# Moving gather tiles between three engines of a graph layer: column tiles every 7 and 24 slots in layer one, every 8 in layers two and three

## The chip, the cores and the metric

The kernel runs on one core of one Trainium2 chip. The metric is the time of one execution on the device in microseconds (us); lower is better. The core's engines run their own instruction streams and meet through semaphores: TensorE (PE, with its weight loads as PEld), VectorE (DVE), ScalarE (ACT), GpSimd (POOL) and SyncE (SP). A "q" behind an engine's name (DVEq) is its sequencer, which also runs the register work.

## The reference

Three relational graph layers over 6250 nodes of 128 features and 106250 edges of 8 types, then a residual and a layer norm:

```python
def _rgcn_layer(x, src, dst, edge_type, W, W_root, b):
    out = x @ W_root + b
    x_src = x[src]
    for r in range(R):                       # R = 8
        mask = (edge_type == r).astype(x.dtype)
        agg = segment_sum(x_src * mask[:, None], dst, num_segments=n)
        cnt = segment_sum(mask, dst, num_segments=n)
        out = out + (agg / maximum(cnt, 1.0)[:, None]) @ W[r]
    return out
...
h = x
for i in range(3):
    h = _rgcn_layer(h, src, dst, edge_type, Ws[i], W_roots[i], bs[i])
    if i < 2: h = relu(h)
return layernorm(x + h)
```

The edges are sorted by `dst`.

## The kernel before

**Tiles and slots.** The edges are cut into 832 tiles of 128. Four tiles make a slot, so each layer has 208 slots, numbered q = 0 to 207. For each slot the rows `x[src]` of its 512 edges lie in `ring`, a buffer in SBUF of 26 slots. VectorE builds for each tile a 128x128 one-hot of edge against (type, node in a window), weighted with one over the count (`onehot`, L725). TensorE multiplies the two (`ps_a`, L1315, the "sums" of the slot). ScalarE copies the result to `sums` (L1043). Once for two slots, behind every odd slot, TensorE applies the eight type matrices (`ps_o`, 16 matmuls, L1331), and VectorE adds the eight windows of 16 nodes to `out_t` (L737), whose places it first loads into registers (`base_k`).

**Four ways to fetch a tile's rows.** `OWNERS` names who fills a tile's place in the ring.

- GpSimd takes every tile that nobody else has, with one indirect gather from the table in HBM for each (L503). It runs ahead as far as the ring lets it.
- SyncE takes 13 tiles in each layer, with 128 small transfers each.
- ScalarE and VectorE take "column tiles". The layer's input also lies in SBUF transposed, as `h_t` with one column for each node. The engine loads 16 source numbers into registers at a time (`TENSOR_LOAD`, then six register instructions, L327) and copies 16 columns one by one into `act_cols` (L1014) or `dve_cols` (L752). When 128 are there, TensorE turns them (L1292 or L1328) and the engine lands the tile in the ring (L1020, L799, L758).

How many slots the engine spreads one tile's 128 copies over is what the change sets:

```python
COLUMNS = {"act": (GT - 2, (6, 5)), "dve": (GT - 3, (16, 9))}   # L41: (layer one, layers two and three)
...
    while steps:                                # column_tiles(who, kind)
        first = len(found) * steps
        at = [first + k for k in range(steps)]  # the slots in which it copies
        use = at[-1] + (USE_1 if who == "dve" and kind == 0 else USE)
        if use >= NQ - 1: break
        found.append((use * GT + t, at))        # the tile whose rows these are
...
    return range(-(-k * P // len(at)), -(-(k + 1) * P // len(at)))   # columns of the k-th slot
```

A new load of source numbers stands wherever a column's number is a multiple of 16 (`READS`). Column tiles follow one another without a pause, from slot 0 to about slot 195.

**The order of work** is written out by hand, slot by slot, on each engine.

- VectorE, slot q: in layer one `oh_cell` for slot q+13 (L595) first; then the loads of `base_k`, if q is even; then the four one-hots of slot q+2, with the four additions for slot q-2 between them; if q is odd, a wait for the last addition; then its columns.
- ScalarE, slot q: it copies the sums of slot q+1 (L1043); in layer one it copies the turned one-hots of slot q+12 (`oh_cell_t`, L1029); then its columns. With the first of these it also gives the one-hot's buffer back to VectorE.
- TensorE, slot q: sums of slot q+1, type matrices if q is odd, finished columns; in layer one also the count look-up (`ps_w`, L1267) and the turn of `oh_cell` (`ps_r`, L1250) for slots 11 and 12 ahead.

Layer one alone looks up the edge counts, so `oh_cell`, `oh_cell_t`, L1250 and L1267 are in it only. Between layers the result goes through TensorE, is written to the table in HBM, and GpSimd waits for that before its first gather of the next layer.

Of the kernel before, what the change touches and what calls it, by code (L numbers as in the profile page):

```python
# [25 lines left out]
GT = 4  # L26
# [11 lines left out]
LOADS = 8  # L38
READS = {"act": 16, "dve": 16}
SYNC_TILES = (13, 13)  # L40
COLUMNS = {"act": (GT - 2, (6, 5)), "dve": (GT - 3, (16, 9))}  # L41
TURN, LAND, USE = 2, 4, 8
TURN_1, LAND_1, USE_1 = 4, 6, 10
WIN = 16
# [27 lines left out]
def column_tiles(who, kind):  # L72

    t, (steps,) = COLUMNS[who][0], COLUMNS[who][1][kind:kind + 1]
    found = []
    while steps:
        first = len(found) * steps
        at = [first + k for k in range(steps)]
        use = at[-1] + (USE_1 if who == "dve" and kind == 0 else USE)
        if use >= NQ - 1:  # L80
            break
        found.append((use * GT + t, at))
    return found
# [7 lines left out]
def owners(kind):  # L91

    at = spread(16, NQ - 14, SYNC_TILES[1]) if kind else [14, 24] + spread(G + 2, NQ - 20, SYNC_TILES[0] - 2)
    owned = {q * GT + GT - 1: "sync" for q in at}
    for who in COLUMNS:
        owned.update({tile: who for tile, _ in column_tiles(who, kind)})
# [1338 lines left out]
```

## Time and profile before

| what | us |
|---|---|
| median of 3 runs (lowest to highest) | 3057.33 (3052.76 to 3058.47) |
| the profiled execution: time | 3045.59 |
| its span | 3043.8 |
| busy: POOL, PE, ACT, DVE | 2185.3, 2033.8, 1940.1, 1609.0 |

The profiled execution lies 11.7 us under the median. Its span is read as three layers with a pause of GpSimd between them. Busy time leaves out register work, so an engine that loads source numbers seems idle.

### The profile page before, as it was taken

The page shows a single profiled execution, that of the slowest core. Times are in us where ns is not written, and L with a number is a line of the kernel's source. Part 1 is how long each engine was busy: PE and PEld are TensorE (multiplying, and loading weights), DVE is VectorE, ACT ScalarE, POOL GpSimd, SP SyncE. Part 2 cuts the span into 40 slices and gives each one's busy share as a digit, 9 for nine tenths or more (in the row PEclk, how much of TensorE's full clock was granted, in tenths as well). Part 3 has the DMA queues.
Part 4 walks back from the last instruction along what each step waited for, and adds up shares of the span by engine and source line. Part 5 has one row for each costly group of instructions (what it writes and reads, how often), then busy time and mean ns, then how long its engine had stood idle before and what let it go on. Part 6 is the DMA issues. An engine that isn't in the chain of part 4 may idle for free. (4 is left out here: it accounts for less than half of the span.)

```text
span 3043.8 us, 95159 instructions
## 1 busy us (share of the span) xinstructions
PE 2033.8 (67%) x12811; PEld 1842.8 (61%) x12811; DVE 1609.0 (53%) x13025; ACT 1940.1 (64%) x15303; POOL 2185.3 (72%) x2305
## 2 busy tenths in 40 slices
PE   7777777777777766666656665656666566565656
PEld 5666666666766745556555555555565565565556
DVE  6555555555555445555555555544555555555554
ACT  2276666677667567666666666626666666666653
POOL 6777777777777067777777777757777777777773
PEclk9688888788788878777787788778777877778778
DMA  3222222222222032222222222232222222222232
GB/s 104 52 56 56 55 56 56 55 56 55 56 55 55 9 95 55 56 56 56 56 56 55 55 56 56 56 82 59 56 55 56 56 55 55 56 56 55 55 97 67
DMA packets 113491, 178.05 MB, mean 58 GB/s; under 512 B 43047, under 2 KB 73154, under 8 KB 112866
## 3 DMA queue, kind: packets, MB, share of 16 engines
q0 software_dynamic: 73280, 150.22, 19.0%
q1 hardware_dynamic: 39252, 21.65, 2.5%
q14 instruction: 506, 4.15, 0.4%
q8 instruction: 119, 1.95, 0.3%
q10 hardware_dynamic: 334, 0.09, 0.0%
HBM read 162.19 MB, written 9.60 MB: 56 GB/s over the span
## 5 line engine op out<-in xcount | busy, mean ns | idle before, releaser
L503 POOL DMA_INDIRECT ring<-node_table,src_t x1516 | 1435.5, 947 | 567.8 <-issue 337.2
L1014 ACT COPY act_cols<-h_t 128x1 f32 x14208 | 1449.3, 188 | 556.8 <-issue 553.4
L1315 PE MATMUL ps_a<-onehot,ring 128*128 128x128 f32 x4992 | 866.9, 327 | 873.1 <-DMA ring<-node_table,src_t 518.6
L1315 PEld LDWEIGHTS ps_a<-onehot,ring 128*128 128x128 f32 x4992 | 746.6, 229 | 961.4 <-DMA ring<-node_table,src_t 544.2
L725 DVE TENSOR_SCALAR onehot<-iota,key,weight 128x128 f32<-128x128 f32 x2496 | 850.0, 355 | 468.4 <-DVEq L312 467.4
L503 POOL DMA_INDIRECT ring<-in_x,src_t x774 | 746.7, 965 | 247.5 <-issue 187.9
L752 DVE COPY dve_cols<-h_t 128x1 f32 x7168 | 520.2, 145 | 736.2 <-issue 696.3
L1331 PE MATMUL ps_o<-sums,w_rel 128*128 128x128 f32 x4944 | 874.2, 352 | 29.3 <-PEq L312 28.7
L1331 PEld LDWEIGHTS ps_o<-sums,w_rel 128*128 128x128 f32 x4944 | 853.7, 268 | 35.2 <-issue 34.9
L1043 ACT COPY sums<-ps_a 128x512 f32<-128x512 f32 x624 | 360.7, 578 | 263.5 <-ACTq L312 259.7
L737 DVE TENSOR_TENSOR out_t<-out_t,ps_o 128x16 f32 x2496 | 424.7, 170 | 26.9 <-DVEq L312 25.5
L1029 ACT CAST oh_cell_t<-ps_r 64x512 bf16<-64x512 f32 x202 | 116.5, 577 | 127.4 <-ACTq L312 127.0
L595 DVE TENSOR_TENSOR oh_cell<-cell_t,iota_bf 128x256 bf16<-128x256 bf16 x208 | 59.7, 288 | 123.3 <-DVEq L312 117.7
L1267 PE MATMUL ps_w<-count_parts,oh_cell_t 64*128 x832 | 82.0, 171 | 34.7 <-PEq L312 29.6
L1267 PEld LDWEIGHTS ps_w<-count_parts,oh_cell_t 64*128 64x128 bf16 x832 | 54.1, 94 | 80.2 <-issue 63.1
L1250 PE MATMUL ps_r<-ident_bf,oh_cell 128*64 128x128 bf16 x808 | 93.3, 241 | 6.5 <-PEq L312 6.2
L1250 PEld LDWEIGHTS ps_r<-ident_bf,oh_cell 128*64 128x64 bf16 x808 | 65.7, 146 | 11.2 <-issue 6.9
L1195 PE MATMUL ps_r<-h_t,w_root 128*128 128x512 f32 (+1 forms) x78 | 52.2, 787 | 24.6 <-PEq L312 23.9
L956 ACT ACTIVATE out_t<-ps_r,bias 128x512 f32<-128x512 f32 (+1 forms) x39 | 25.8, 662 | 42.3 <-ACTq L312 42.3
L1195 PEld LDWEIGHTS ps_r<-h_t,w_root 128*128 128x128 f32 x78 | 16.6, 252 | 45.2 <-issue 45.2
L977 ACT COPY h_t<-ps_r 128x512 f32<-128x512 f32 (+1 forms) x13 | 7.3, 560 | 44.7 <-ACTq L312 44.7
L644 DVE TENSOR_TENSOR count_cell<-cell_t,iota_bf 128x1024 bf16<-128x1024 bf16 x52 | 35.6, 684 | 0.0
(157 smaller groups left out, 653.2 us busy)
## 6 DMA issues: line engine op xcount, KB each, us to landing
ring<-node_table SPq DMA_DIRECT2D x3328, 0.5 KB
ring<-in_x SPq DMA_DIRECT2D x1664, 0.5 KB
ring<-node_table,src_t POOLq DMA_INDIRECT x1516
ring<-in_x,src_t POOLq DMA_INDIRECT x774
node_table<-ring SPq DMA_DIRECT2D x24, 256.0 KB
out_rows<-ring SPq DMA_DIRECT2D x12, 256.0 KB
act_row_idx<-in_src ACTq DMA_DIRECT2D x111, 0.5 KB
w_rel<-in_L_gnn_Ws SPq DMA_DIRECT2D x3, 512.0 KB
```

Source lines behind the costliest of these rows:

```text
L503: nc.gpsimd.indirect_dma_start(out=ring[:, q % G, t, :], out_offset=None, in_=source, in_offset=bass.IndirectOffsetOnAxis(ap=src_t[:, q * ...
L725: ins = nc.vector.tensor_scalar(onehot[:, b, t, :], iota_1[:, :], key[:, col:col + 1], weight[:, col:col + 1], ALU.is_equal, ALU.mult)
L737: nc.vector.tensor_tensor(here, here, ps_o[b][:, at:at + WIN], ALU.add).then_inc(added, 1)
L752: ins = nc.vector.tensor_copy(dve_cols[:, b, e:e + 1], sources[e % reads])
L1014: ins = nc.scalar.copy(act_cols[:, b, e:e + 1], sources[e % reads])
L1029: nc.scalar.copy(oh_cell_t[:, b, :], bank[0:CELLS, :]).then_inc(turned_full[b], 1)
L1043: nc.scalar.copy(sums[:, b, :, at:at + GT, :].rearrange("p r t w -> p t r w"), ps_a[a][:, :].rearrange("p (t r w) -> p t r w", r=R, t=GT))\
L1195: nc.tensor.matmul(ps_r[b][:, 0:block_cols(n)], w_root[:, :], h_t[:, n * BLK:n * BLK + block_cols(n)], start=True, stop=True).then_inc(r_f ...
L1250: ins = nc.tensor.matmul(bank[0:CELLS, t * P:(t + 1) * P], oh_cell[:, b, :, t], ident_bf[:, :], start=True, stop=True)
L1267: ins = nc.tensor.matmul(ps_w[r][:, at:at + NEAR * PARTS], oh_cell_t[:, b, t * P:(t + 1) * P], count_parts[:, bass.ds(bucket[t], NEAR), :] ...
L1315: ins = nc.tensor.matmul(ps_a[b][:, t * KEYS:(t + 1) * KEYS], ring[:, q % G, t, :], onehot[:, b, t, :], start=True, stop=True)
L1331: ins = nc.tensor.matmul(ps_o[b][:, 0:PAIR * WIN], w_rel[:, r, :], sums[:, b, r, :, :].rearrange("p t w -> p (t w)"), start=(r == 0), stop ...
```

## The change

Two numbers for each engine, in the table that sets how many slots a column tile is spread over:

```diff
-COLUMNS = {"act": (GT - 2, (6, 5)), "dve": (GT - 3, (16, 9))}
+COLUMNS = {"act": (GT - 2, (7, 5)), "dve": (GT - 3, (24, 8))}
```

| tiles filled by | layer one, before | now | layers two and three, each, before | now |
|---|---|---|---|---|
| ScalarE | 33 | 28 | 39 | 39 |
| VectorE | 12 | 8 | 22 | 24 |
| SyncE | 13 | 13 | 13 | 13 |
| GpSimd | 774 | 783 | 758 | 756 |

What stands on VectorE in layers two and three, in an odd slot and the even slot behind it, from the columns on. Before, the load of source numbers stands among the copies, at another place in each slot of a tile, and one slot in nine has none:

```order
L752 COPY dve_cols<-h_t 128x1 x7
L315 TENSOR_LOAD dve_row_idx
L327 ISA x6
L752 COPY dve_cols<-h_t 128x1 x8
L315 TENSOR_LOAD base_k
L782 ISA x3
...
L752 COPY dve_cols<-h_t 128x1 x8
L315 TENSOR_LOAD dve_row_idx
L327 ISA x6
L752 COPY dve_cols<-h_t 128x1 x6
```

Now, with the left out one-hots and additions (L725, L737) in the same place:

```order
L315 TENSOR_LOAD dve_row_idx
L327 ISA x6
L752 COPY dve_cols<-h_t 128x1 x16
L315 TENSOR_LOAD base_k
L782 ISA x3
...
L315 TENSOR_LOAD dve_row_idx
L327 ISA x6
L752 COPY dve_cols<-h_t 128x1 x16
```

Each slot now has 16 copies, where it had 14 or 15, and one load, which stands ahead of all of them.

On ScalarE in layer one, two slots of a tile before:

```order
L1029 CAST oh_cell_t<-ps_r 64x512
L315 TENSOR_LOAD act_row_idx
L327 ISA x6
L1014 COPY act_cols<-h_t 128x1 x16
L315 TENSOR_LOAD act_row_idx
L327 ISA x6
L1014 COPY act_cols<-h_t 128x1 x6
L1043 COPY sums<-ps_a 128x4x8x16
L1029 CAST oh_cell_t<-ps_r 64x512
L1014 COPY act_cols<-h_t 128x1 x10
L315 TENSOR_LOAD act_row_idx
L327 ISA x6
```

and now:

```order
L1029 CAST oh_cell_t<-ps_r 64x512
L315 TENSOR_LOAD act_row_idx
L327 ISA x6
L1014 COPY act_cols<-h_t 128x1 x16
L315 TENSOR_LOAD act_row_idx
L327 ISA x6
L1014 COPY act_cols<-h_t 128x1 x3
L1043 COPY sums<-ps_a 128x4x8x16
L1029 CAST oh_cell_t<-ps_r 64x512
L1014 COPY act_cols<-h_t 128x1 x13
L315 TENSOR_LOAD act_row_idx
L327 ISA x6
```

A slot has 18 or 19 copies, where it had 21 or 22; a tile's eight loads spread over seven slots and not six.

## Rows read from the trace of the kernel before

**Rows 1.** The page, part one: busy time, share of the span, instructions of each engine

```profile
PE 2033.8 (67%) x12811; PEld 1842.8 (61%) x12811; DVE 1609.0 (53%) x13025; ACT 1940.1 (64%) x15303; POOL 2185.3 (72%) x2305
```

**Rows 2.** Timeline of POOL: start, us, instruction, count, idle before; ends of layers one, two

```profile
997.00 0.94 POOL L503 DMA_INDIRECT ring<-in_x,src_t  x1 [0.30 <-issue]
1078.19 0.94 POOL L503 DMA_INDIRECT ring<-node_table,src_t  x1 [80.25 <-POOLq L312]
...
2024.13 0.94 POOL L503 DMA_INDIRECT ring<-node_table,src_t  x1 [0.30 <-issue]
2025.38 0.94 POOL L503 DMA_INDIRECT ring<-node_table,src_t  x1 [0.31 <-issue]
```

**Rows 3.** Timeline of PE: sums of slots 198, 206, 207; last sums of layers two, three

```profile
1027.27 1.15 PE L1315 MATMUL ps_a<-onehot,ring 128*128 128x128 f32 x8 [0.22 <-PEq L312]
...
1052.24 1.15 PE L1315 MATMUL ps_a<-onehot,ring 128*128 128x128 f32 x8 [1.25 <-PEq L312]
1056.75 1.11 PE L1315 MATMUL ps_a<-onehot,ring 128*128 128x128 f32 x8
...
2029.32 1.16 PE L1315 MATMUL ps_a<-onehot,ring 128*128 128x128 f32 x8 [1.69 <-DMA ring<-node_table,src_t]
...
3003.93 1.16 PE L1315 MATMUL ps_a<-onehot,ring 128*128 128x128 f32 x8
```

**Rows 4.** Waits of PE, 160 to 1010 us and 1110 to 2000: us, times, longest

```profile
PE ps_a L1315 <- DMA ring<-in_x: 2.5, 2, 1.3
...
PE ps_a L1315 <- DMA ring<-node_table,src_t: 248.6, 105, 4.5
```

**Rows 5.** Groups by line, 160 to 1010 us: busy, mean ns, idle before

```profile
L1014 ACT COPY act_cols<-h_t 128x1 f32 x4041 | 412.0, 188 | 143.6 <-issue 141.7
L1029 ACT CAST oh_cell_t<-ps_r 64x512 bf16<-64x512 f32 x189 | 109.1, 577 | 109.9 <-ACTq L312 109.6
...
L752 DVE COPY dve_cols<-h_t 128x1 f32 x1520 | 111.0, 145 | 182.6 <-issue 166.0 <-DVEq L312 4.6 <-DVE weight L712 0.8
L595 DVE TENSOR_TENSOR oh_cell<-cell_t,iota_bf 128x256 bf16<-128x256 bf16 x190 | 54.8, 288 | 107.3 <-DVEq L312 104.4 <-ACTq L1027 2.7
```

**Rows 6.** Timeline of PE and DVE, one round of two slots late in layer one

```profile
1012.88 2.61 PE L1331 MATMUL ps_o<-sums,w_rel 128*128 128x128 f32 x16
...
1015.72 0.45 PE L1250 MATMUL ps_r<-ident_bf,oh_cell 128*64 128x128 bf16 x4
...
1016.44 0.29 DVE L595 TENSOR_TENSOR oh_cell<-cell_t,iota_bf 128x256 bf16<-128x256 bf16 x1 [3.84 <-DVEq L312]
...
1018.14 0.35 DVE L725 TENSOR_SCALAR onehot<-iota,key,weight 128x128 f32<-128x128 f32 x1 [1.41 <-DVEq L312]
...
1019.93 1.15 PE L1315 MATMUL ps_a<-onehot,ring 128*128 128x128 f32 x8 [1.67 <-PEq L312]
```

**Rows 7.** Timeline of DVE: first one-hots in slots 0, 2, 32, layer two; 0, layer three

```profile
1102.68 1.11 DVE L725 TENSOR_SCALAR onehot<-iota,key,weight 128x128 f32<-128x128 f32 x4 [22.69 <-DVEq L312]
...
1109.66 0.35 DVE L725 TENSOR_SCALAR onehot<-iota,key,weight 128x128 f32<-128x128 f32 x1 [0.83 <-DVEq L312]
...
1240.20 0.47 DVE L725 TENSOR_SCALAR onehot<-iota,key,weight 128x128 f32<-128x128 f32 x1 [0.98 <-DVEq L312]
...
2075.72 1.27 DVE L725 TENSOR_SCALAR onehot<-iota,key,weight 128x128 f32<-128x128 f32 x4 [21.57 <-DVEq L312]
```

**Rows 8.** Timeline of DVE, slots 28 and 29 of layer two, first one-hots and columns

```profile
1221.72 0.35 DVE L725 TENSOR_SCALAR onehot<-iota,key,weight 128x128 f32<-128x128 f32 x1 [0.76 <-DVEq L312]
...
1224.75 0.88 DVE L752 COPY dve_cols<-h_t 128x1 f32 x13 [1.50 <-issue]
1225.55 0.34 DVE L725 TENSOR_SCALAR onehot<-iota,key,weight 128x128 f32<-128x128 f32 x1
...
1229.07 0.76 DVE L752 COPY dve_cols<-h_t 128x1 f32 x11 [1.67 <-issue]
1230.71 0.35 DVE L725 TENSOR_SCALAR onehot<-iota,key,weight 128x128 f32<-128x128 f32 x1 [0.88 <-DVEq L312]
```

**Rows 9.** Timeline of DVE, an even slot of layer one, load ahead of all copies

```profile
712.34 0.35 DVE L725 TENSOR_SCALAR onehot<-iota,key,weight 128x128 f32<-128x128 f32 x1 [1.06 <-DVEq L312]
...
715.34 0.77 DVE L752 COPY dve_cols<-h_t 128x1 f32 x8 [1.56 <-issue]
```

**Rows 10.** Groups by line, 1110 to 2000 us (197 slots): VectorE's columns

```profile
L752 DVE COPY dve_cols<-h_t 128x1 f32 x2787 | 202.0, 145 | 273.1 <-issue 261.4
```

## The prediction

> **What bounds the kernel now.** The page's first part comes first [rows 1]: GpSimd is busy for 72% of the span and VectorE, with 53%, least of the four. That is an average over three layers, so I read next where GpSimd stops in each layer and where TensorE's sums stop. In layer one the last gather starts at 997.00 us [rows 2] and the last sums at 1056.75 [rows 3], 59.75 us later: GpSimd doesn't set the end of layer one. In layer two the two starts are 2025.38 and 2029.32, 3.94 us apart [rows 2, 3]: there it does. The waits agree [rows 4]. In the body of layer one TensorE's sums wait 2.5 us for gathered rows in all, in that of layer two 248.6 us. Gathers start 1.25 us apart [rows 2].
>
> So layer one has another limit. Between 160 and 1010 us it takes 850 us for 189 slots, by the count of `oh_cell_t` copies [rows 5], or 4.50 us for a slot. Three rounds come close to that. ScalarE waits only ahead of `oh_cell_t`, 109.9 us, so its own work is (850 - 109.9)/189 = 3.92 us a slot. VectorE waits mostly ahead of `oh_cell`, 107.3 us, so its own is 3.93. The third round has no columns in it: type matrices, turn, `oh_cell`, load of the windows' places, one-hots, sums, and the type matrices again. One such round runs from 1012.88 to the end of the sums at 1021.08 [rows 6], 8.20 us for two slots, or 4.10. Three rounds of nearly one length wait for each other in turn, and 4.50 comes out.
>
> Layers two and three run at GpSimd's pace: 758 gathers of 1.25 us over 208 slots make 4.55 us a slot. VectorE is close behind. Early in layer two it has rows in plenty and doesn't wait at all: from slot 2's one-hots at 1109.66 to slot 32's at 1240.20 it takes 4.35 us a slot [rows 7]. Its margin is 0.20 us.
>
> **Layer one, ScalarE.** A tile costs ScalarE its 128 copies with the loads between: (412.0 + 143.6) us over 4041/128 = 31.6 tiles, 17.6 us [rows 5]. Over seven slots and not six it weighs 2.51 us a slot for 2.93. ScalarE's own round falls by 0.42 to 3.50.
>
> **Layer one, VectorE.** A tile costs (111.0 + 182.6)/11.9 = 24.7 us [rows 5], 1.03 us a slot over 24 for 1.54 over 16. Its round falls from 3.93 to 3.42.
>
> The round without columns stays at 4.10 and is then the longest. The pace can't fall below it, and needn't fall at all, if that round sets it already. I take the middle, 4.30 us for 4.50: with 190 slots that have columns, -38 us. The bounds are 0 and GpSimd's end. It now has nine more gathers, 997.00 + 9 x 1.25 = 1008.2 for the last, and with layer two's 3.94 us behind it the last sums can't start before 1012.2, so the gain ends at 44.6. The nine gathers cost nothing themselves, since 59.75 us cover them; were the cover gone, 11.2 us. Nine fewer turns on TensorE, landings and fetches of source numbers come with it, and none is waited for now.
>
> For the same nine gathers the Trainium skill has a rule that speaks against the change ("Perfetto Trace Analysis", section "Identifying the Most-Contended Engine"): the engine with the highest occupancy is the bottleneck and is to be worked on first. By that rule GpSimd, with its 72%, sets the time, and layer one gets 11.2 us longer. The trace disagrees in layer one, by the 59.75 us.
>
> **Layers two and three, VectorE.** Two gathers fewer would take 2.5 us from each layer, if GpSimd still set the pace. But VectorE now copies 16 columns a slot, with one load ahead of all. I price a pair of slots from rows that have the same pieces.
>
> - Even slot: from the first one-hot to the first copy behind a load that stands first, 712.34 to 715.34, 3.00 us [rows 9]. From the first of 13 copies to the next one-hot it is 0.80 us [rows 8], 0.061 a copy, so 16 take 0.98. Sum 3.98 us; the slot with the load behind one copy took 1225.55 - 1221.72 = 3.83.
> - Odd slot: 1230.71 - 1225.55 = 5.16 us with a load and 14 copies [rows 8]. Two copies more, at up to 0.061 each, make it 5.25 at most, since the load of the windows' places covers a part.
>
> Together 9.23 us, 4.62 a slot. That is the lower bound, with nothing for a tile's first slot, its landing, or odd stops. The upper bound prices the load by VectorE's idle time. Over 197 slots it is now 273.1/197 = 1.39 us a slot [rows 10]. With the load first it would be 1.56 in even slots [rows 9] and in odd ones 1.67 plus the 0.28 of the three copies that still ran under it [rows 8], 1.95; the mean, 1.76, is 0.37 more. With 1.8 copies more at 0.061, 4.35 becomes 4.83. I take 4.75: between the two, above the middle, since the lower sum leaves pieces out. VectorE is then slower than GpSimd's 4.54 and sets these layers.
>
> What stands behind it: layer two's slots 0 and 1 take 6.98 us [rows 7], 7.2 with their added copies. 190 more slots of 4.75 put slot 192's first one-hot at 1102.68 + 7.2 + 902.5 = 2012.4. Sums follow a first one-hot by 1.79 us [rows 6]. From there 13 slots with almost no columns remain. Layer one's last nine take 29.5 us [rows 3], the first of them still with columns; 13 make some 39. The last sums start at 2053 and not at 2029.32: +24 us. Layer three, from 2075.72, comes to 3026 for 3003.93 [rows 3, 7]: +22. At 4.62 it would be about nothing, at 4.83 +39 and +38. The sharp point is 4.61 us: up to there GpSimd still ends last, at 2.5 us less for a layer. ScalarE isn't touched here, and TensorE, which only waits less for rows and more for one-hots, pays nothing.
>
> **The sum.** -38 + 24 + 22 = +8 us. Against the profiled execution's 3045.59 that is 3053.6; the median of the runs lies 11.7 us above that execution, so I expect 3065. About 0.2%, 6 us, is what a measurement of this kernel can tell from no change.
>
> **The rivals** (times on the median's scale).
>
> - VectorE's slot stays at or under 4.61 us, because the loads hide behind the additions and stops are few. GpSimd sets layers two and three, -5 us in all, and layer one's gain stays: -43, 3014. For it: the bare pieces come to 4.62. Against it: VectorE's measured 4.35 already holds stops that bare pieces lack. Chance 0.22.
> - Layer one doesn't get faster, because the round without columns sets it. Then +46 alone, 3103. For it: rounds like that of [rows 6] are on PE and DVE only, with no copy in them. Against it: it is 0.40 us under the pace. It decides from a pace of about 4.47. Chance 0.17.
> - The most-occupied engine sets every layer: nine gathers more and four fewer, 5 x 1.25 = +6, 3063.5. Against it: layer one's 59.75 us. It is the rule of the page named above. Chance 0.05.
> - Both bounds at once, either way (4.83 with no gain in layer one, or 4.65 with 44 us): 0.06, half to each side.
>
> **Chances and range.** The forecast has 0.50. Its own range is 3042 to 3088, from 4.68 to 4.80 us a slot and -30 to -44 us in layer one. Because two large terms nearly cancel, it falls on all sides: 0.25 slower, 0.13 within 0.2%, 0.12 faster. With the rivals: slower 0.25 + 0.17 + 0.02 + 0.03 = 0.47, same 0.13 + 0.03 = 0.16, faster 0.12 + 0.22 + 0.03 = 0.37. From 3012 to 3104 the range holds the forecast, most of the first rival and most of the second, a little over 8 in 10.
>
> **What the profile after would show.** In layer one: last gather near 1008, last sums between 1012 and 1026, a wait for gathered rows at most in the last slots, ScalarE's columns near 2.5 us a slot. In layers two and three: TensorE's waits for gathered rows almost gone, waits for one-hots in their place; VectorE without waits, 4.7 to 4.8 us from slot to slot; the last gather some 25 us ahead of the last sums. Wrong it would be if sums in layers two and three still wait for rows (first rival), or if layer one's last sums stay past 1045 (second). A different place of the load's stop in odd slots, which no row of before shows with the load ahead of all copies, would move the time most: 0.05 us a slot are 19 us over the two layers.

## The result

The changed kernel takes 3038.1 us (median of 5 runs, 3037.55 to 3039.6), the kernel before 3052.76 (5 runs, 3051.66 to 3058.47). The ratio is 0.9947, interval 0.9933 to 0.9962: 0.53% faster. I had forecast 3065 us and slower as the likeliest side. The time lies in the range; the direction is wrong.

**Where the time went.** The profiled execution took 3038.1 us, its span is 3036.3, 7.5 less than before. The other 7.2 of the 14.7 us are the distance of the profiled execution before, 3045.59, from the median of its five runs, and no trace shows where they lie. The starts of GpSimd's gathers and of TensorE's sums split that by layer. First GpSimd, the last gathers of layers one and two and the first ones behind them (start, duration, idle time ahead in brackets), against [rows 2]:

```profile
1011.30 0.94 POOL L503 DMA_INDIRECT ring<-in_x,src_t  x1 [0.30 <-issue]
1037.33 1.02 POOL L503 DMA_INDIRECT ring<-node_table,src_t  x1 [25.09 <-POOLq L312]
...
1984.77 0.95 POOL L503 DMA_INDIRECT ring<-node_table,src_t  x1 [0.30 <-issue]
2027.04 0.97 POOL L503 DMA_INDIRECT ring<-node_table,src_t  x1 [41.32 <-POOLq L312]
```

And TensorE's last sums of the three layers, against [rows 3]:

```profile
1008.73 2.08 PE L1315 MATMUL ps_a<-onehot,ring 128*128 128x128 f32 x8 [3.80 <-DMA ring<-in_x,src_t]
1015.64 1.11 PE L1315 MATMUL ps_a<-onehot,ring 128*128 128x128 f32 x8
...
2005.66 1.11 PE L1315 MATMUL ps_a<-onehot,ring 128*128 128x128 f32 x8
...
2995.19 1.11 PE L1315 MATMUL ps_a<-onehot,ring 128*128 128x128 f32 x8
```

| stretch | before | after | forecast | measured |
|---|---|---|---|---|
| layer one, to its last sums | 1056.75 | 1015.64 | -38 | -41.1 |
| layer two, first gather to last sums | 951.1 | 968.3 | +24 | +17.2 |
| layer three, the same | 951.7 | 968.2 | +22 | +16.4 |
| pauses and end | 84.2 | 84.2 | 0 | 0.0 |

In layer one the last sums now start 4.34 us behind the last gather and wait 3.80 us for its rows; before it was 59.75 us. GpSimd ends layer one. In layer two they start 20.89 us behind the last gather, before 3.94: there GpSimd no longer ends it. The limits have changed places.

TensorE's waits say the same, against [rows 4] (total us, times, longest). From 160 to 1010 us:

```profile
PE ps_a L1315 <- PEq L312: 153.0, 108, 2.6
PE ps_a L1315 <- DMA ring<-in_x,src_t: 19.0, 6, 4.1
```

and from 1110 to 2000 us:

```profile
PE ps_a L1315 <- PEq L312: 339.4, 99, 4.8
PE ps_a L1315 <- DVE onehot L725: 3.0, 1, 3.0
```

In layer two the 248.6 us of waiting for gathered rows are gone. In their place TensorE's sequencer waits. The trace doesn't name for what; that it is for one-hots, which VectorE delivers late, fits VectorE's timeline below. In layer one a wait for gathered rows appears.

Groups by line from 160 to 1010 us show the two engines in layer one, against [rows 5] (busy, mean ns, idle before):

```profile
L1014 ACT COPY act_cols<-h_t 128x1 f32 x3553 | 367.8, 190 | 121.4 <-issue 120.9
...
L1043 ACT COPY sums<-ps_a 128x512 f32<-128x512 f32 x203 | 117.6, 579 | 38.3 <-ACTq L312 37.8
L1029 ACT CAST oh_cell_t<-ps_r 64x512 bf16<-64x512 f32 x194 | 112.4, 579 | 126.7 <-ACTq L312 126.7
...
L752 DVE COPY dve_cols<-h_t 128x1 f32 x1013 | 79.6, 146 | 134.1 <-issue 120.4 <-DVEq L312 4.0
```

A tile still costs ScalarE (367.8 + 121.4)/(3553/128) = 17.6 us. Without its waits ahead of `sums` and `oh_cell_t` it needs (850 - 38.3 - 126.7)/194 = 3.53 us a slot; 3.50 was forecast. VectorE's tile costs (79.6 + 134.1)/7.9 = 27.0 us for 24.7, so 1.13 us a slot and not 1.03.

VectorE in layer two, against [rows 7, 8]: the first one-hots, an even and an odd slot in the middle, and slot 192.

```profile
1061.18 1.11 DVE L725 TENSOR_SCALAR onehot<-iota,key,weight 128x128 f32<-128x128 f32 x4 [22.11 <-DVEq L312]
...
1068.01 0.54 DVE L725 TENSOR_SCALAR onehot<-iota,key,weight 128x128 f32<-128x128 f32 x1 [0.75 <-DVEq L312]
...
1304.31 0.34 DVE L725 TENSOR_SCALAR onehot<-iota,key,weight 128x128 f32<-128x128 f32 x1 [0.74 <-DVEq L312]
...
1307.31 1.06 DVE L752 COPY dve_cols<-h_t 128x1 f32 x16 [1.56 <-issue]
1308.29 0.34 DVE L725 TENSOR_SCALAR onehot<-iota,key,weight 128x128 f32<-128x128 f32 x1
...
1311.71 1.06 DVE L752 COPY dve_cols<-h_t 128x1 f32 x16 [1.99 <-issue]
1313.50 0.34 DVE L725 TENSOR_SCALAR onehot<-iota,key,weight 128x128 f32<-128x128 f32 x1 [0.73 <-DVEq L312]
...
1966.85 0.35 DVE L725 TENSOR_SCALAR onehot<-iota,key,weight 128x128 f32<-128x128 f32 x1 [0.73 <-DVEq L312]
```

The even slot takes 1308.29 - 1304.31 = 3.98 us, the odd one 5.21. From slot 2 (1068.01) to slot 192 (1966.85) it is 898.84/190 = 4.73 us a slot, where GpSimd gave 4.55 before. Each load of source numbers is seen as idle time ahead of 16 copies, 1.56 and 1.99 us. The groups by line from 1110 to 2000 us have that idle time in sum, against [rows 10] (busy, mean ns, idle before):

```profile
L725 DVE TENSOR_SCALAR onehot<-iota,key,weight 128x128 f32<-128x128 f32 x773 | 263.2, 356 | 86.5 <-DVEq L312 86.5
L752 DVE COPY dve_cols<-h_t 128x1 f32 x2896 | 193.4, 145 | 327.0 <-issue 326.4
```

773/4 = 193 slots carry 327.0 us of it, 1.69 us a slot for 1.39 before. That is 0.30 us more, for 2896/193 = 15.0 copies a slot against 2787/197 = 14.1. The page alone would not show any of this: VectorE's busy share even falls, from 53% to 52% [rows 1]. Register work isn't counted, and the number of VectorE's tiles is 56 in both kernels: four fewer in layer one, two more in each of the others.

```profile
PE 2033.6 (67%) x12806; PEld 1872.5 (62%) x12806; DVE 1591.9 (52%) x13025; ACT 1889.6 (62%) x14658; POOL 2197.5 (72%) x2310
```

### The profile page after: what moved, and what is told of

Read it like the earlier page. It is cut to its first block and busy times, and to the rows that moved or that the text cites. A ratio compares the mean times of both kernels' runs of the same rounds, so it can differ in the third digit from the quotient of the medians.

```text
span 3036.3 us, 94193 instructions
## 1 busy us (share of the span) xinstructions
PE 2033.6 (67%) x12806; PEld 1872.5 (62%) x12806; DVE 1591.9 (52%) x13025; ACT 1889.6 (62%) x14658; POOL 2197.5 (72%) x2310
## 3 DMA queue, kind: packets, MB, share of 16 engines
q8 instruction: 119, 1.95, 0.3%
## 5 line engine op out<-in xcount | busy, mean ns | idle before, releaser
L1014 ACT COPY act_cols<-h_t 128x1 f32 x13568 | 1391.6, 190 | 553.5 <-issue 551.8
L1315 PEld LDWEIGHTS ps_a<-onehot,ring 128*128 128x128 f32 x4992 | 756.0, 232 | 963.0 <-issue 932.8
L725 DVE TENSOR_SCALAR onehot<-iota,key,weight 128x128 f32<-128x128 f32 x2496 | 849.6, 356 | 357.8 <-DVEq L312 357.8
L503 POOL DMA_INDIRECT ring<-in_x,src_t x783 | 758.1, 968 | 250.5 <-issue 180.9
L752 DVE COPY dve_cols<-h_t 128x1 f32 x7168 | 490.9, 145 | 826.5 <-issue 811.6
L1331 PE MATMUL ps_o<-sums,w_rel 128*128 128x128 f32 x4944 | 901.9, 360 | 9.9 <-PEq L312 9.0
L1331 PEld LDWEIGHTS ps_o<-sums,w_rel 128*128 128x128 f32 x4944 | 884.1, 277 | 12.7 <-issue 12.6
L737 DVE TENSOR_TENSOR out_t<-out_t,ps_o 128x16 f32 x2496 | 427.6, 171 | 23.2 <-DVEq L312 21.7
L1206 PEld LDWEIGHTS ps_a<-count_bkt,count_cell 128*128 128x128 bf16 x208 | 26.0, 148 | 16.0 <-issue 16.0
```

The source lines that it names most:

```text
L503: nc.gpsimd.indirect_dma_start(out=ring[:, q % G, t, :], out_offset=None, in_=source, in_offset=bass.IndirectOffsetOnAxis(ap=src_t[:, q * ...
L725: ins = nc.vector.tensor_scalar(onehot[:, b, t, :], iota_1[:, :], key[:, col:col + 1], weight[:, col:col + 1], ALU.is_equal, ALU.mult)
L737: nc.vector.tensor_tensor(here, here, ps_o[b][:, at:at + WIN], ALU.add).then_inc(added, 1)
L752: ins = nc.vector.tensor_copy(dve_cols[:, b, e:e + 1], sources[e % reads])
L1014: ins = nc.scalar.copy(act_cols[:, b, e:e + 1], sources[e % reads])
L1315: ins = nc.tensor.matmul(ps_a[b][:, t * KEYS:(t + 1) * KEYS], ring[:, q % G, t, :], onehot[:, b, t, :], start=True, stop=True)
```

## The experiments

All times are medians; each ratio is against runs of the kernel before on the same chip. Only numbers of `COLUMNS` change, except in the third experiment.

**E1, layer one's part alone.**

```diff
-COLUMNS = {"act": (GT - 2, (6, 5)), "dve": (GT - 3, (16, 9))}
+COLUMNS = {"act": (GT - 2, (7, 5)), "dve": (GT - 3, (24, 9))}
```

> Layer one's part of the change alone: ScalarE 7 slots, VectorE 24; layers two and three as before (VectorE 9 slots). Two-part theory (layer one gains, layers two and three lose): layer one's last sums start near 1015 us, 3 to 5 us behind GpSimd's last gather, and layers two and three stay at 951 us each from first gather to last sums, so 40 to 48 us under before. Rival, the most occupied engine sets all layers: nine more gathers, 11 us over before. Rival, layers two and three lose nothing by their part: about as fast as the changed kernel, 15 us under before.

Measured: 3002.34 us for 3049.32, ratio 0.9846 (0.9833 to 0.986), 47 us faster.

**E2, the part of layers two and three alone.**

```diff
-COLUMNS = {"act": (GT - 2, (6, 5)), "dve": (GT - 3, (16, 9))}
+COLUMNS = {"act": (GT - 2, (6, 5)), "dve": (GT - 3, (16, 8))}
```

> Layers two and three's part alone: VectorE 8 slots there; layer one as before. Two-part theory: VectorE takes 4.73 us a slot in both layers, the last sums are some 20 us behind the last gather, each layer is 16 to 18 us longer, 30 to 36 us over before. Rival, GpSimd still sets them: two gathers fewer in each, 5 us under before.

Measured: 3082.19 us for 3049.32, ratio 1.0107 (1.0092 to 1.0123), 33 us slower. TensorE's last sums of layers one and two, in E1:

```profile
1013.50 1.16 PE L1315 MATMUL ps_a<-onehot,ring 128*128 128x128 f32 x8 [0.26 <-DMA ring<-in_x,src_t]
...
1986.71 1.16 PE L1315 MATMUL ps_a<-onehot,ring 128*128 128x128 f32 x8 [0.18 <-DMA ring<-node_table,src_t]
```

and in E2:

```profile
1058.22 1.11 PE L1315 MATMUL ps_a<-onehot,ring 128*128 128x128 f32 x8
...
2048.90 1.11 PE L1315 MATMUL ps_a<-onehot,ring 128*128 128x128 f32 x8
```

E1 has the changed kernel's layer one (1013.50 for 1015.64) and, from its first gather at 1035.15, the old length of layer two, 951.6 us. E2 has the old layer one and a layer two of 969.6 us from its first gather at 1079.35. The two effects add: -47 + 33 = -14, and the whole change measured -14.7.

**E5, the same copies with the load behind eight of them.** Is it the number of copies and loads that costs layers two and three their time, or the load's place ahead of all copies? In the eight-slot tiles the slots get 24, 16 (six times) and 8 copies and not 16 each, so that from the second slot on a load stands behind 8 copies. The first slot of a tile then has two loads and the last none. The number of tiles, copies and loads is that of the changed kernel.

```diff
-COLUMNS = {"act": (GT - 2, (6, 5)), "dve": (GT - 3, (16, 9))}
+COLUMNS = {"act": (GT - 2, (7, 5)), "dve": (GT - 3, (24, 8))}
...
-    return range(-(-k * P // len(at)), -(-(k + 1) * P // len(at)))
+    edge = lambda n: -(-n * P // len(at)) + (8 if len(at) == 8 and 0 < n < 8 else 0)
+    return range(edge(k), edge(k + 1))
```

> The changed kernel, but in layers two and three the eight slots of a VectorE tile have 24, 16, 16, 16, 16, 16, 16 and 8 columns, so that from the second slot on a load of source numbers stands behind eight copies and not ahead of all; copies, loads and gathers are the same in number. Theory that the load's place costs the time: even slots fall from 4.0 to about 3.5 us, odd ones stay at 5.2 to 5.3, VectorE's mean is 4.45 to 4.55 us, GpSimd sets layers two and three again, 45 to 52 us under before and 30 to 35 under the changed kernel. Rival, the number of copies and loads costs it, wherever they stand: 4.7 us a slot and the time of the changed kernel, 15 us under before.

Measured: 2997.17 us for 3049.32, ratio 0.9827 (0.9814 to 0.984), 52 us faster. VectorE's timeline: the first one-hots of a tile's last slot and of the next tile's first, then an odd slot and the even one behind it (the new line of code moves each number by one):

```profile
1308.16 0.34 DVE L726 TENSOR_SCALAR onehot<-iota,key,weight 128x128 f32<-128x128 f32 x1
...
1311.30 0.35 DVE L726 TENSOR_SCALAR onehot<-iota,key,weight 128x128 f32<-128x128 f32 x1 [0.99 <-DVEq L313]
...
1317.85 0.34 DVE L726 TENSOR_SCALAR onehot<-iota,key,weight 128x128 f32<-128x128 f32 x1
...
1319.43 0.58 DVE L753 COPY dve_cols<-h_t 128x1 f32 x8
1321.51 0.58 DVE L753 COPY dve_cols<-h_t 128x1 f32 x8 [1.51 <-issue]
1323.07 0.40 DVE L726 TENSOR_SCALAR onehot<-iota,key,weight 128x128 f32<-128x128 f32 x1 [0.98 <-DVEq L313]
...
1324.42 0.57 DVE L753 COPY dve_cols<-h_t 128x1 f32 x8
1326.08 0.58 DVE L753 COPY dve_cols<-h_t 128x1 f32 x8 [1.09 <-issue]
1326.58 0.34 DVE L726 TENSOR_SCALAR onehot<-iota,key,weight 128x128 f32<-128x128 f32 x1
```

The odd slot takes 5.22 us, as in the changed kernel. The even slot takes 1326.58 - 1323.07 = 3.51 us for 3.98: the idle time behind the load is 1.09 us and not 1.56, because, as I read it, the eight copies run while the sequencer loads. In this odd slot nothing is gained. There VectorE first waits for the last addition, and the eight copies that no longer stand at the slot's end leave the load of the windows' places bare, 0.98 us for 0.73. The slot without a load takes 3.14 us and the one with two 6.55, together 9.69; the same two take 1327.44 - 1317.48 = 9.96 in the changed kernel. So of a tile's eight slots the three other even ones bring most, 0.47 us each. From slot 2 (1067.38) to slot 192 (1930.79) VectorE takes 4.54 us a slot, in layer three (2909.16 - 2037.65)/190 = 4.59. Layer two ends with GpSimd again:

```profile
1979.45 0.95 POOL L504 DMA_INDIRECT ring<-node_table,src_t  x1 [0.30 <-issue]
```

```profile
1983.14 1.16 PE L1316 MATMUL ps_a<-onehot,ring 128*128 128x128 f32 x8
```

3.69 us lie between the two, and layer two takes 948.8 us from its first gather at 1034.39, 2.4 less than before: the price of two gathers. In its body VectorE still sets the pace. From 1070 to 1960 us TensorE's sums wait in their queue and hardly for rows:

```profile
PE ps_a L1316 <- PEq L313: 363.4, 132, 4.4
PE ps_a L1316 <- DMA ring<-node_table,src_t: 0.2, 1, 0.2
```

The last slots have almost no columns, and in them VectorE catches up before GpSimd's last gather. So the place of the loads is what made layers two and three longer. The added copies and loads don't lengthen them as long as VectorE stays under some 4.61 us a slot, but they use up its slack, 4.54 and 4.59 us a slot where it needed 4.35 early in layer two before [rows 7]. E5 is the fastest version here. Its 5 us ahead of E1, on the same chip, are just under the 0.2% that can be told.

**E3 and E4, ScalarE alone and VectorE alone in layer one.**

```diff
-COLUMNS = {"act": (GT - 2, (6, 5)), "dve": (GT - 3, (16, 9))}
+COLUMNS = {"act": (GT - 2, (7, 5)), "dve": (GT - 3, (16, 9))}
```

> Of layer one's part ScalarE's alone: 7 slots, VectorE stays at 16; layers two and three as before. Theory that three rounds of one length wait for each other: the pace between slots 24 and 192 falls by about half of what both give (4.50 to some 4.33 us), 20 to 30 us under before. Rival, ScalarE alone holds layer one: the pace goes to 4.16, last sums reach GpSimd's last gather, 40 us under before or more. Rival, VectorE alone: no change.

Measured: 3001.49 us for 3045.56, ratio 0.9852 (0.983 to 0.9873), 44 us faster. The slot comes near the first theory's 4.33 us (4.28, below), the gain is that of its rival.

```diff
-COLUMNS = {"act": (GT - 2, (6, 5)), "dve": (GT - 3, (16, 9))}
+COLUMNS = {"act": (GT - 2, (6, 5)), "dve": (GT - 3, (24, 9))}
```

> Of layer one's part VectorE's alone: 24 slots, ScalarE stays at 6; layers two and three as before. Theory of three rounds of one length: a part of the gain, 10 to 20 us under before, pace some 4.40 us. Rival, ScalarE alone holds layer one: no change that can be told. Rival, VectorE alone: 40 us under before.

Measured: 3044.06 us for 3045.56, ratio 0.9996 (0.9983 to 1.0009), no change.

**E6, ScalarE every eight slots.** Against E1 this gives GpSimd four gathers more in layer one.

```diff
-COLUMNS = {"act": (GT - 2, (6, 5)), "dve": (GT - 3, (16, 9))}
+COLUMNS = {"act": (GT - 2, (8, 5)), "dve": (GT - 3, (24, 9))}
```

> Layer one's part alone, with ScalarE at eight slots and not seven (four more gathers for GpSimd, 787); layers two and three as before. Theory that GpSimd's end is now layer one's limit: its last sums follow its last gather, 5 us later than with seven slots, and so 5 us over that kernel. Rival, ScalarE's and VectorE's rounds still set the end: layer one is shorter by up to 10 us.

Measured: 3009.3 us for 3049.32, ratio 0.9871 (0.9856 to 0.9886), 7 us slower than E1. Its last gather of layer one starts at 1017.67 and its last sums at 1021.65, 8.2 us later than in E1 both, and from 160 to 1010 us TensorE waits for gathered rows:

```profile
PE ps_a L1315 <- DMA ring<-in_x,src_t: 67.0, 29, 3.9
```

From 310 to 692 us none of these waits stands, and the slot is shorter than E1's. The sums of slots 40 and 136 start, in E1 and then in E6 (with one run of the type matrices), at

```profile
308.28 1.15 PE L1315 MATMUL ps_a<-onehot,ring 128*128 128x128 f32 x8 [1.26 <-PEq L312]
...
702.68 1.33 PE L1315 MATMUL ps_a<-onehot,ring 128*128 128x128 f32 x8 [1.87 <-PEq L312]
```

```profile
307.15 1.15 PE L1315 MATMUL ps_a<-onehot,ring 128*128 128x128 f32 x8 [1.32 <-PEq L312]
308.13 1.95 PE L1331 MATMUL ps_o<-sums,w_rel 128*128 128x128 f32 x16
...
692.54 1.15 PE L1315 MATMUL ps_a<-onehot,ring 128*128 128x128 f32 x8 [1.90 <-PEq L312]
```

That is (702.68 - 308.28)/96 = 4.11 us a slot in E1 and 4.01 in E6. From then on rows are late, and the gain is lost: GpSimd ends layer one.

**What the four say together.** The groups by line from 160 to 900 us have one `oh_cell_t` copy for each slot, and in the idle time ahead of it ScalarE's wait. First the kernel before, then E4, E3, E1 and E6:

```profile
L1029 ACT CAST oh_cell_t<-ps_r 64x512 bf16<-64x512 f32 x164 | 94.7, 577 | 96.6 <-ACTq L312 96.4
```

```profile
L1029 ACT CAST oh_cell_t<-ps_r 64x512 bf16<-64x512 f32 x166 | 96.0, 578 | 92.7 <-ACTq L312 92.4
```

```profile
L1029 ACT CAST oh_cell_t<-ps_r 64x512 bf16<-64x512 f32 x173 | 100.0, 578 | 127.7 <-ACTq L312 127.7
```

```profile
L1029 ACT CAST oh_cell_t<-ps_r 64x512 bf16<-64x512 f32 x178 | 102.8, 578 | 113.1 <-ACTq L312 113.1
```

```profile
L1029 ACT CAST oh_cell_t<-ps_r 64x512 bf16<-64x512 f32 x179 | 103.3, 577 | 126.2 <-ACTq L312 126.1
```

| kernel | eased in layer one | us a slot, 740/count | last sums behind last gather |
|---|---|---|---|
| before | none | 4.51 | 59.8 |
| E4 | VectorE | 4.46 | 48.5 |
| E3 | ScalarE | 4.28 | 4.1 |
| E1 | both | 4.16 | 4.1 |
| E6 | both, ScalarE more | 4.13, rows late from some 700 us | 4.0 |

ScalarE's relief alone brings 0.23 us of its 0.42, VectorE's alone 0.05 of its 0.51. What VectorE saves in E4 turns into waiting ahead of `oh_cell`. Before, and in E4:

```profile
DVE oh_cell L595 <- DVEq L312: 91.4, 69, 3.1
```

```profile
DVE oh_cell L595 <- DVEq L312: 152.7, 93, 3.5
```

That is 61 us more in 740. Once ScalarE is eased, VectorE's relief does shorten the slot, by another 0.12 us, but the layer's end can't use it: at 4.28 us GpSimd's last gather already sets it. A further ease of ScalarE takes off another 0.10 us while rows are there (4.11 to 4.01). That is under the 4.10 of the round without columns [rows 6], so the length of that one round is no floor: its type matrices took 2.61 us, where E6 shows 1.95.

TensorE's mean granted clock from 160 to 900 us rises as the slots get shorter: 0.85 of 2.4 GHz before and in E4, 0.88 in E3, 0.89 in E1 and E6. Whether that is a part of the cause or comes of it, no run here separates.

## Why the prediction was wrong

**The size of two terms, and the level.** The forecast stood 27 us too high. On the scale of the profiled executions it was 3053.6 against 3038.1, 15.5 us: 12.4 of them are the terms for layers two and three, 3.1 the one for layer one. The other 11.7 are the offset to the median that I carried over from the kernel before. The changed kernel's profiled execution equals its median, so there the offset was 0. The step that failed first is the size of the terms for layers two and three, "+24 +22": they measured +17.2 and +16.4 in the trace, +33 together in E2. The second is "I take the middle, 4.30", and its -38 measured -41.1. As a sum of two large terms with opposite signs, 15 us change its sign, and slower became faster.

**Layers two and three: the mechanism held, the size was too big.**
- The even slot was priced at 3.98 us and took 3.98; the odd one at 5.25 at most and took 5.21. The bare pair gives 4.60 a slot, the lower bound 4.62.
- The slot that I took, 4.75, measured 4.73; over 190 slots that is 3.7 us a layer. The bound by idle time had 0.37 us more of it a slot, measured were 0.30.
- The tail from slot 192's first one-hot to the last sums was put at 1.79 + 39 = 40.8 us and took 2005.66 - 1966.85 = 38.8. Slots 0 and 1 took 6.83 us for 7.2, and the first one-hots came 0.6 us sooner behind the first gather. These three and the slots make 6.7 us in layer two, about what was missed.
- "A different place of the load's stop in odd slots" as the largest risk was wrong: E5 moves the load there and the slot stays at 5.22. Most of it lies in the even slots.

**Layer one: the end was right, the way to it was not.**
- GpSimd's end as the limit held: the last sums follow the last gather by 4.34 us. The gain was 41.1 for a cap of 44.6, because GpSimd came to its last gather 3.1 us later than 997.00 + 9 x 1.25. E6 shows the cap from the other side.
- The middle between 4.10 and 4.50, 4.30, had no row behind it. Measured: 4.16 in E1. That -38 came so near is luck: GpSimd's end cut the gain off at -41, and by the same sum 190 slots of 4.16 would have made some -65. It would have been enough to ask which slot reaches the cap: 4.50 - 44.6/190 = 4.27. E3, at 4.28, reaches it.
- "The pace can't fall below it", 4.10, was wrong: E6 runs at 4.01 until its rows are late.
- "Three rounds of nearly one length" as equal partners is refuted. ScalarE's relief alone (E3) shortens the slot by 0.23 us and carries the layer to GpSimd's end; VectorE's (E4), in a round of the same own length, shortens it by 0.05 and counts only once ScalarE is eased. But ScalarE's round alone doesn't set 4.50 either: it waits some 0.6 us a slot, and only about half of its relief comes back. What that wait is made of stays open.

**The rivals.** The first, GpSimd sets layers two and three, was 0.12 us a slot away (4.73 for 4.61), and E5 shows it come true with the load elsewhere: at 4.54 and 4.59 GpSimd ends both layers. The second, no gain in layer one, is refuted by E1. The third has GpSimd set every layer and is refuted by the 41.1 us that layer one lost with nine gathers more. Its rule is that of the Trainium skill ("Perfetto Trace Analysis", section "Identifying the Most-Contended Engine"): the engine with the highest occupancy is the one to work on first. The trace disagrees where GpSimd had slack: nine gathers more, and layer one 41.1 us shorter. It agrees where GpSimd has none: E6's four gathers more cost 7 us against E1. And VectorE, the least busy of the four at 52%, sets layers two and three: from 1110 to 1950 us it is busy for 444.1 of 840 us, GpSimd for 635.6.

## What to carry to other kernels

- When a forecast is the difference of two large terms, run each edit alone: here one half was worth 47 us and the other cost 33, and the whole hid a version that is 52 us faster.
- For a relief that ends at another engine's limit, work out which pace reaches that limit, not which pace the relief gives.
- A load into registers leaves the engine idle once the work queued ahead of it is done, here for 1.56 us behind the additions and 1.09 behind eight copies. Put it behind some copies, and ask of each slot which wait is already there to hide it.

## What the runs showed of the hardware

- Loading 16 source numbers shows on VectorE as 1.56 us of idle time ahead of the copies where it stands right behind the additions. Behind eight copies of 0.57 us in sum it is 1.09 us, 0.47 less, nearly what the copies take: the load seems to run while the engine works off what is queued.
- The same move is worth nothing in an odd slot, with a wait ahead of the copies and a second load close behind: 1.99 + 0.73 us of idle time became 1.51 + 0.98, and the slot stayed at 5.22 us.
- The kernel before has medians of 3045.6, 3049.3 and 3052.8 us in three sets of runs, 0.24% apart, so an offset between the median and one profiled execution can't be carried to another kernel.
